# Grouped-query attention in a two-layer decoder: query and key weights centred on chip, probabilities and gated output split in token order and turned by transposing DMAs

## The chip, the cores and the metric

One Trainium2 (trn2) chip, one core of it. The metric is the device time of one whole execution of the program in microseconds; lower is better. Matrix products run on TensorE (PE; PEld is its loading of weights), elementwise work on VectorE (DVE), ScalarE (ACT) and GpSimd (POOL). SyncE (SP) issues the DMAs of the stage that changes.

## The reference

A two-layer pre-norm decoder on x of shape (16, 128, 512), f32: a quantised state-space mixer, a cross attention, a mixture of experts, then grouped-query attention (GQA), a latent cross attention and a gated feed-forward part, each added to x behind a layernorm. The change touches the fourth of the six parts alone:

```python
def _L1_attn_ref(x, w_qkv, w_o, q_norm_w, q_norm_b, k_norm_w, k_norm_b):
    qkv = x @ w_qkv.T
    qg, k, v = jnp.split(qkv, [2 * H * D, 2 * H * D + KV * D], axis=-1)
    q, gate = jnp.split(qg, 2, axis=-1)
    ...
    q = _layernorm(q, q_norm_w, q_norm_b)
    k = _layernorm(k, k_norm_w, k_norm_b)
    ...
    q = _rope(q, cos, sin)
    k = _rope(k, cos, sin)
    ...
    scores = jnp.where(causal[None, None], scores, -jnp.inf)
    attn = jax.nn.softmax(scores, axis=-1)
    out = jnp.einsum('bhqk,bhkd->bhqd', attn, v)
    out = out.transpose(0, 2, 1, 3).reshape(B, S, H * D)
    out = out * jax.nn.sigmoid(gate)
    return out @ w_o.T
```

H is 16 query heads, KV is 4 key and value heads, D is 128. The layernorms of q and k run over the 128 numbers of each head, so each head's mean is taken away first.

## The kernel before

**Stages.** The kernel runs one stage after another, with a barrier between. The GQA stage (`stage_gqa`, from L1749) begins with a layernorm of x (`stage_norm`, from L1097), which leaves the normalised x turned and split into two bf16 parts, `zh` and `zl`. Meanwhile GpSimd builds tables and splits the first set of weights into two bf16 parts in 8 pieces (`split_piece`: a copy to bf16 at L1785, a subtraction at L1787). A product of two split operands is three bf16 matmuls (`split_matmul`, L1092 to L1094).

**Units.** The main loop has 64 units: 4 sets (one key and value head with its 4 query heads) by 16 sequences of 128 tokens. SBUF holds two sets of split weights. The weights of the next set are loaded by SP at a set's start (L1777, L1779) and split by GpSimd one piece a step in the steps 8 to 15 of the set. The first projection of a set waits for the last piece.

**Order.** Each engine has a list of parts, each with a lag: in step i it does the part with lag l for unit i - l (`staggered`, L65), in the order of the list. Everything waits in that order. The lists are at L1919 (POOL), L1978 (ACT), L2075 (DVE) and L2153 (PE). For PE a step is: q projection of unit i; output product `wo` of i - 4; probability transposes `pT_t` (L2125) of i - 2; k and v projection of i; gate projection of i - 1; transposes of the rotated q and k (L2109, L2103) of i - 1; transposes `oT_t` of the gated output (L2142) of i - 3; product `pv` (L2134, f32, 4 heads) of i - 2; scores (L2117) with a mask product (L2118) of i - 1.

**The other engines, for a unit.** ACT copies q (L1929), k (L1934) and v (L1935) out of PSUM. DVE takes per-head statistics (L2022, then small operations to L2034), subtracts the mean (L2035), multiplies with the cosine table (L2040), adds the sine half that POOL made (L1908 makes it, L2043 adds it) and scales by 1/std (L2049; POOL makes 1/std by a power, L1913). Behind the scores DVE takes the row maximum (L2004, L2007), ACT the exponentials (L1960), DVE their sums (L2011). ACT copies the turned probabilities from PSUM (L1965). DVE scales the output and multiplies it by the gate (`normalise`, L1990). ACT rounds the turned output to bf16 (`o_high`, L1970) and DVE makes the low part (`o_low`, L1995). DVE adds the product to x (`residual`, L2000).

**The last set** (steps from 48 on) carries the next stage's layernorm along: `norm_stats` (DVE, L2057 to L2062, lag 5), `norm_root` (POOL, L1917), `norm` (DVE, L2068, lag 6), `norm_high` (ACT, L1976, lag 6), `norm_low` (DVE, L2073, lag 7). SP turns each of the 16 results with two transposing DMAs (L1886) as soon as its low part is there. ACT may round result t only when the DMAs of result t - 2 have landed:

```python
                def norm_high(i, s):
                    t = i - L
                    act.wait_ge(nz_ready, t + 1)
                    wait(act, turned[s], t // 2 * 32)
```

Of the kernel before, what the change touches and what calls it, by code (L numbers as in the profile page):

```python
# [10 lines left out]
ALU = mybir.AluOpType  # L11
# [8 lines left out]
P = 128  # L20
# [1076 lines left out]
def stage_norm(c, name, zh, zl, gate=None, rows=None, early_sync=None,  # L1097
               early_gpsimd=None, beside=None, z=None):
# [10 lines left out]
    with ExitStack() as tmp, nc.Block() as block:  # L1109
# [34 lines left out]
        def _(dve):  # L1144
            step = Steps(dve, steps)
            ln_stats_dve(dve, step, lambda t: at(c.X, t), c.st[:], c.var[:], std_ready, var_ready,
                         c.mean[:], c.rstd[:], NT, 1, LN_EPS)

# [600 lines left out]
def stage_gqa(c, d):  # L1749
# [15 lines left out]
    b_q, b_kv, b_g, b_qT, b_s, b_pT, b_o, b_out = (bank(c, b) for b in range(8))  # L1765
    with ExitStack() as keep:
# [7 lines left out]
        w_in, wh_ready, wl_ready = sem("w_loaded"), sem("wh_ready"), sem("wl_ready")  # L1774

# [15 lines left out]
        if True:  # L1791
# [9 lines left out]
            def prepare(g):  # L1801
# [18 lines left out]
                g.wait_ge(w_in, 32)  # L1820
# [3 lines left out]
            stage_norm(c, "n3", zh, zl, early_sync=first_loads, early_gpsimd=prepare, z=zr)  # L1824
# [7 lines left out]
        v = place([P, 4, DH1])  # L1832
        th = place([P, 4, 512])
# [6 lines left out]
        pT = place([P, 512])  # L1840
        o = place([P, 512])
        oh = place([P, 512], BF16)
        ol = place([P, 512], BF16)
        q_ps, kv_ps, g_ps, kT_ps, qT_ps, s_ps, pT_ps, pv_ps, oT_ps, wo_ps = (
            sem(x + "_psum") for x in ("q", "kv", "gate", "kT", "qT", "scores", "pT", "pv", "oT", "wo"))
        rq, rk, v_ready, th_ready, kT_ready, qT_ready, exp_ready, pT_ready, oh_ready = (
            sem(x + "_ready") for x in ("q_raw", "k_raw", "v", "tanh", "kT", "qT", "exp", "pT", "oh"))
        vs, var_ready, xc_ready, rc_ready, rot_sum, rot_ready, mx_ready, sum_ready, rs_ready, go, ol_ready, x_done = (
            sem(x) for x in ("var_steps", "var_ready", "centred", "cos_ready", "rot_sum", "rot_ready", "max_ready",
# [14 lines left out]
        NCUTS = [L + 4, L + 6, L + 8]  # L1864
# [4 lines left out]
        with nc.Block() as block:  # L1869
            @block.sync  # L1870
            def _(sp):
                for g in range(1, SETS):
                    sp.wait_ge(wl_ready, g * PIECES)
                    load_set(sp, g)
                e = latent_early(c)
                sp.wait_ge(wl_ready, SETS * PIECES)
                sp.dma_start(e["wqk"], d["w_qk"].rearrange("r (a h) n -> a r h n", a=2)).then_inc(first_l["wqk"], 16)
                sp.dma_start(e["wk"], d["w_kckv"].rearrange("h k d -> k h d")).then_inc(first_l["wk"], 16)
                sp.wait_ge(wo_ps, L)
                sp.dma_start(e["kv"], d["ctx"].rearrange("b t d -> t b d")).then_inc(first_l["kv"], 16)  # L1880
                sp.dma_start(e["tab"], d["rope_kv"]).then_inc(first_l["tab"], 16)
                sp.dma_start(e["wo"], d["w_lo"][0:WO_RING * P].rearrange("(h k) n -> k h n", k=P)).then_inc(first_l["wo"], 16)
                for t in range(NT):
                    sp.wait_ge(nl_ready, t + 1)
                    for j, ap in enumerate((zh, zl)):
                        sp.dma_start_transpose(ap[:, :, t * P:(t + 1) * P], zp[:, t % 2 * 2 + j, :]).then_inc(turned[t % 2], 16)  # L1886
                for x in first_l.values():
                    sp.wait_ge(x, 16)
                for x in turned:
                    sp.wait_ge(x, NT // 2 * 32)  # L1890

            @block.gpsimd
            def _(g):
                def piece(s, j, slot):
                    g.wait_ge(w_in, (s + 1) * 32)
# [6 lines left out]
                def sines(i, s):  # L1902
                    g.wait_ge(xc_ready, i + 1)
# [15 lines left out]
                staggered(g, U, [(0, root), (0, sines), (5, norm_root, last_set(5))]  # L1919
# [4 lines left out]
            def _(act):  # L1924
# [6 lines left out]
                def kv_copy(i, s):  # L1931
# [3 lines left out]
                    act.activation(at(v, i % 4), b_kv[:, DH1:2 * DH1], ACT.Copy).then_inc(v_ready, 1)  # L1935

                def tanh(i, s):
                    act.wait_ge(g_ps, i + 1)
                    wait(act, go, (i - 3) * HS)
                    act.activation(at(th, i % 4), b_g, ACT.Tanh, scale=0.5).then_inc(tanh_ready, 1)  # L1940
                    act.wait_ge(w_in, 32)
                    act.wait_ge(tanh_ready, i + 1)
                    act.activation(at(th, i % 4), at(th, i % 4), ACT.Copy, scale=0.5, bias=0.5).then_inc(th_ready, 1)

                def kT_copy(i, s):
                    act.wait_ge(kT_ps, i + 1)
                    wait(act, s_ps, i)
                    act.activation(kT[:], b_s[:, 0:P], ACT.Copy).then_inc(kT_ready, 1)
# [6 lines left out]
                def exp(i, s):  # L1955
                    act.wait_ge(nmx_ready, i + 1)
                    wait(act, pT_ps, i - 1)
# [4 lines left out]
                def pT_copy(i, s):  # L1962
                    act.wait_ge(pT_ps, i + 1)
                    wait(act, pv_ps, i)
                    act.activation(pT[:], b_pT, ACT.Copy).then_inc(pT_ready, 1)  # L1965

                def o_high(i, s):
                    act.wait_ge(oT_ps, i + 1)
                    wait(act, wo_ps, i)
                    act.activation(oh[:], b_out, ACT.Copy).then_inc(oh_ready, 1)  # L1970

                def norm_high(i, s):
# [793 lines left out]
```

## Time and profile before

| what | value |
|---|---|
| time, median of 3 runs | 3795.46 us (3794.69 to 3796.62) |
| the profiled execution's own time | 3796.0 us |
| its span, first to last instruction | 3794.0 us |
| mean granted TensorE clock | 0.913 |
| PE busy over the span | 3216.1 us (85%) |
| DVE busy over the span | 2807.8 us (74%) |
| ACT busy over the span | 1577.3 us (42%) |
| POOL busy over the span | 1781.7 us (47%) |

The span runs from the first to the last instruction; the own time also has what lies around them, 2 us. The shares are means over stages with different limits: the stage that changes has its layernorm from 1623 us on and its main loop from some 1670 to 2538 us of the span, and only rows from there tell what limits it.

### The profile page before, as it was taken

To read this page: it belongs to the slowest core of one execution; us is meant where nothing else is said; L and a number is where in the kernel's file an instruction comes from. 1 tells how busy PE (TensorE), PEld (TensorE's weight loads), DVE (VectorE), ACT (ScalarE), POOL (GpSimd) and SP (SyncE) were. 2 spreads that over 40 slices of the span, in tenths; PEclk is the share of its full clock that TensorE was granted. 3 is DMA by queue.
4 is the path that set the end of the run, shared out by engine and by line. 5 is a ranking of instruction groups with operands and counts; after the bars stand their busy time and mean duration, and the time that the engine had idled before them with its cause. 6 is when DMAs were issued, how large, how long until landed. Compare 5 with 4: busy or idle time off the path is not lost. (4 is left out here: it accounts for less than half of the span.)

```text
span 3794.0 us, 62184 instructions
## 1 busy us (share of the span) xinstructions
PE 3216.1 (85%) x17378; PEld 2004.7 (53%) x17378; DVE 2807.8 (74%) x4744; ACT 1577.3 (42%) x2750; POOL 1781.7 (47%) x1188
## 2 busy tenths in 40 slices
PE   2479975699899527669999999978999999978999
PEld 1168842588576414236565665644555555544444
DVE  5779966799777565278878797964877888885555
ACT  3567736677344212124343443433444444432111
POOL 1289942899501035254425253333666666651221
PEclk9689987899899558879999999977999999998999
DMA  3100011000100244220100002020000000000001
GB/s 125 45 1 1 0 45 45 1 0 0 56 22 15 106 150 132 64 82 1 39 0 31 8 0 68 17 52 20 12 11 11 11 11 11 6 20 25 25 25 44
DMA packets 74094, 126.67 MB, mean 33 GB/s; under 512 B 26878, under 2 KB 36590, under 8 KB 71186
## 3 DMA queue, kind: packets, MB, share of 16 engines
q1 hardware_dynamic: 68466, 116.92, 9.0%
q0 software_dynamic: 3920, 8.44, 1.1%
q8 instruction: 48, 0.79, 0.1%
q10 hardware_dynamic: 1616, 0.16, 0.0%
q14 instruction: 44, 0.36, 0.0%
HBM read 100.67 MB, written 20.64 MB: 32 GB/s over the span
## 5 line engine op out<-in xcount | busy, mean ns | idle before, releaser
L739 DVE TENSOR_TENSOR_SCAN X<-wq_in,pair 128x1024 f32<-128x1024 f32 x256 | 562.4, 2265 | 49.7 <-ACT wq_in L704 24.5
L781 POOL TENSOR_TENSOR X<-X,cbc 128x1024 f32<-128x1024 f32 x256 | 539.8, 2135 | 22.9 <-DVE X L739 20.1
L833 PE MATMUL pair<-X,ident_f 128*128 128x256 f32 x2048 | 486.8, 381 | 14.4 <-POOL X L781 14.4
L833 PEld LDWEIGHTS pair<-X,ident_f 128*128 128x128 f32 x2048 | 371.3, 191 | 64.9 <-POOL X L781 19.9
L704 ACT ACTIVATE wq_in<-dt,A 128x508 f32 (+1 forms) x512 | 325.3, 707 | 131.8 <-DVE X L739 131.6
L1092 PE MATMUL pair<-arena 128*128 128x512 bf16 (+1 forms) x960 | 364.8, 380 | 6.6 <-DVE arena L1995 2.3
L1093 PE MATMUL pair<-arena 128*128 128x512 bf16 (+1 forms) x960 | 364.6, 380 | 0.0
L1094 PE MATMUL pair<-arena 128*128 128x512 bf16 (+1 forms) x960 | 364.5, 380 | 0.0
L1913 POOL TENSOR_TENSOR arena<-arena,minus_half 128x5 f32<-128x5 f32 x64 | 103.2, 1613 | 482.8 <-DVE arena L2034 482.8
L2415 POOL TENSOR_TENSOR arena<-arena 128x512 f32<-128x512 f32 x192 | 241.6, 1272 | 152.8 <-DVE arena L2441 152.8
L1092 PE MATMUL pair<-arena,zh 128*128 (+2 forms) x768 | 268.1, 349 | 25.7 <-POOL arena L1787 23.4
L2421 POOL TENSOR_TENSOR arena<-arena 128x512 bf16<-128x512 f32 x192 | 222.2, 1158 | 116.9 <-ACT arena L2388 116.7
L1093 PE MATMUL pair<-arena,zh 128*128 (+2 forms) x768 | 268.4, 349 | 0.0
L1094 PE MATMUL pair<-arena,zl 128*128 (+2 forms) x768 | 268.1, 349 | 0.0
L2441 DVE TENSOR_TENSOR arena<-pair,arena 128x512 f32<-128x512 f32 x384 | 250.7, 682 | 6.3 <-PE pair L1094 4.6
L2450 DVE SCALAR_TENSOR_TENSOR X<-pair,arena,X 128x512 f32 (+1 forms) x256 | 190.5, 746 | 79.8 <-PE pair L1094 78.4
L822 PE MATMUL pair<-b_diag,dtuT 128*128 128x256 bf16 x1024 | 156.8, 277 | 13.7 <-DVE X L739 11.4
L1094 PEld LDWEIGHTS pair<-arena 128*128 128x128 bf16 (+1 forms) x960 | 94.1, 98 | 113.8 <-issue 1.0
L1092 PEld LDWEIGHTS pair<-arena 128*128 128x128 bf16 (+1 forms) x960 | 94.4, 98 | 109.7 <-issue 4.7
L1093 PEld LDWEIGHTS pair<-arena 128*128 128x128 bf16 (+1 forms) x960 | 94.1, 98 | 98.7 <-issue 1.6
L2577 POOL TENSOR_TENSOR ff_wh<-ff_wf,zero 128x1536 bf16<-128x1536 f32 x11 | 30.2, 2748 | 227.0 <-PE pair L1094 226.8
L1092 PE MATMUL pair<-zh,ff_wh 128*128 (+1 forms) x352 | 134.1, 381 | 1.8 <-PEq L1109 1.8
(394 smaller groups left out, 7474.3 us busy)
## 6 DMA issues: line engine op xcount, KB each, us to landing
arena<-in_w_qkv SPq DMA_DIRECT2D x4, 2560.0 KB, 9.0
ff_wf<-in_ff_w SPq DMA_DIRECT2D x11, 768.0 KB, 4.2
cbc<-c_rows SPq DMA_DIRECT2D x8, 1024.0 KB, 7.7
ex_wf<-in_ex_w SPq DMA_DIRECT2D x8, 1024.0 KB, 5.8
arena<-in_w_latent SPq DMA_DIRECT2D x16, 512.0 KB, 3.5
ex_kept<-kept_counts SPq DMA_DIRECT2D x7, 1024.0 KB, 7.9
expert_sums<-moe_zeros SPq DMA_DIRECT2D x1, 4864.0 KB, 14.7
w_in_f<-in_w_in SPq DMA_DIRECT2D x1, 4096.0 KB, 13.5
```

The lines of the kernel that those rows point to most:

```text
L704: ins = act.activation(out[:, :, n, 1:], src[:, :, 1:], ACT.Exp, scale=col(at(c.A, i), nq * SN + n))
L739: dve.tensor_tensor_scan(hst[:, k % RING, :], a, PR[k % 2][:], 0.0, ALU.mult, ALU.add).then_inc(h_ready, 1)
L781: g.tensor_tensor(hst[:, k % RING, :], hst[:, k % RING, :], cbc[:, nq, b0 * SN * P:(b0 + 2) * SN * P], ALU.mult).then_inc(hc_ready, 1)
L822: ins = pe.matmul(out[:, :, hh * HP:(hh + 1) * HP], dtuT[:, s, (b0 + b) * 2 + hh, :], bdiag[:, b0 + b, hh, nq * SN:(nq + 1) * SN, :], star ...
L833: ins = pe.matmul(out, c.ident_f[:], src[:, :, n, :], start=False, stop=(nq == NST // SN - 1 and p == 1 and n == SN - 1))
L1092: pe.matmul(out, lh, rh, start=start, stop=False)
L1093: pe.matmul(out, lh, rl, start=False, stop=False)
L1094: return pe.matmul(out, ll, rh, start=False, stop=stop)
L2415: g.tensor_tensor(A[:, n, :], A[:, n, :], B[:, n, :], ALU.add).then_inc(y_ready, 1)
L2421: g.tensor_tensor(yl[:, s * NQC + n, :], A[:, n, :], yh[:, s * NQC + n, :], ALU.subtract).then_inc(yl_ready, 1)
L2441: ins = dve.tensor_tensor(rows(buf[:, chunk, :]), src, repeated(tab[:, which, chunk, :], 4), ALU.mult)
L2450: dve.scalar_tensor_tensor(xt, b_out[j % 2], at(rsum, i % 4)[:, j:j + 1], xt, ALU.mult, ALU.add).then_inc(x_done, 1)
```

## The change

All in the GQA stage and the layernorm ahead of it:

- The means of q and k are taken out of the weights once: for each set DVE takes the mean over the 128 columns of each head from the f32 weights (`centre`: a sum, a scaling and a subtraction over 128 x 640, four times a set). The first set's are centred behind the statistics of the layernorm (`early_vector`), the others' in the steps 4 to 7 of the set before. GpSimd's splitting waits for the centring. The subtraction of the mean from q and k (L2035) and two small operations go; POOL's sine half and DVE's cosine product now wait for the copies alone.
- PE no longer turns the probabilities and the gated output. ACT rounds them to bf16 (`p_high`, `o_high`), POOL makes the low parts (`p_low`, `o_low`), and SP turns each by two transposing DMAs (`turn_p`, `turn_o`). DVE makes the low part of v from PSUM. `pv` becomes a split product: 12 bf16 matmuls of 128 columns for 8 f32 passes.
- Lags grow: `pv` and `normalise` 2 to 3, `residual` 4 to 5, the row maximum 1 to 2, the layernorm parts by one each. The scores have a PSUM bank of their own. `th`, the gate, has 2 buffers in place of 4.
- SP's list is written out by steps. In step n it turns the probabilities of n - 2, then the output of n - 3, then, from n = 57 on, the layernorm result n - 57.

```diff
+        def centre(dve, g, k):
+            cols = wf[:, k * QKV:k * QKV + H5 * DH1].rearrange("p (h n) -> p h n", h=H5)
...
+            dve.tensor_reduce(wmean, cols, AX.X, ALU.add).then_inc(wm_steps, 1)
...
+            dve.tensor_scalar(wmean, wmean, 1.0 / DH1, None, ALU.mult).then_inc(wm_steps, 1)
...
+            dve.tensor_tensor(cols, cols, spread(wmean, DH1), ALU.subtract).then_inc(centred, 1)
...
-                g.wait_ge(w_in, 32)
+                g.wait_ge(centred, KD)
...
+                def turn_p(i):
+                    sp.wait_ge(pl_ready, i + 1)
+                    wait(sp, pv_ps, i - 1)
+                    for src, dst in ((ph, pTh), (pl, pTl)):
+                        sp.dma_start_transpose(dst[:, i % 2], src).then_inc(p_turned[i % 2], 16)
+
+                def turn_o(i):
+                    sp.wait_ge(ol_ready, i + 1)
+                    wait(sp, wo_ps, i)
+                    for src, dst in ((oh, oTh), (ol, oTl)):
+                        sp.dma_start_transpose(dst, src).then_inc(o_turned[i % 2], 16)
...
+                for n in range(U + 9):
+                    if n % NT == 0 and n // NT + 1 < SETS:
+                        sp.wait_ge(wl_ready, (n // NT + 1) * PIECES)
+                        load_set(sp, n // NT + 1)
...
+                    if 0 <= n - 2 < U:
+                        turn_p(n - 2)
+                    if 0 <= n - 3 < U:
+                        turn_o(n - 3)
+                    if n >= L + 9:
+                        turn_z(n - L - 9)
...
+                def p_low(i, s):
+                    g.wait_ge(ph_ready, i + 1)
+                    g.tensor_tensor(pl, ex[:, s, :], ph, ALU.subtract).then_inc(pl_ready, 1)
+
+                def o_low(i, s):
+                    g.wait_ge(oh_ready, i + 1)
+                    g.tensor_tensor(ol, o, oh, ALU.subtract).then_inc(ol_ready, 1)
+
-                staggered(g, U, [(0, root), (0, sines), (5, norm_root, last_set(5))]
+                staggered(g, U, [(2, p_low), (0, sines), (0, root), (3, o_low), (6, norm_root, last_set(6))]
...
+                def p_high(i, s):
+                    act.wait_ge(exp_ready, (i + 1) * HS)
+                    wait(act, p_turned[1 - s], (i + 1) // 2 * 32)
+                    act.activation(ph, ex[:, s, :], ACT.Copy).then_inc(ph_ready, 1)
...
                 def o_high(i, s):
+                    act.wait_ge(go, (i + 1) * HS)
+                    wait(act, o_turned[1 - s], (i + 1) // 2 * 32)
+                    act.activation(oh, o, ACT.Copy).then_inc(oh_ready, 1)
...
-                staggered(act, U, [(2, exp), (0, q_copy), (2, tanh), (2, pT_copy), (0, kv_copy), (1, qT_copy), (1, kT_copy),
-                                   (3, o_high), (6, norm_high, last_set(6))], peel=4, cuts=NCUTS)
+                staggered(act, U, [(2, exp), (2, p_high), (0, q_copy), (0, kv_copy), (1, qT_copy), (1, kT_copy),
+                                   (3, o_high), (1, tanh), (7, norm_high, last_set(7))], peel=4, cuts=NCUTS)
...
+                def v_low(i, s):
+                    dve.wait_ge(v_ready, i + 1)
+                    dve.tensor_tensor(at(vl, i % 4), b_kv[:, DH1:2 * DH1], at(vh, i % 4), ALU.subtract).then_inc(vl_ready, 1)
...
-                    dve.tensor_tensor(heads(raw[:, s, :], H5), heads(raw[:, s, :], H5), spread(mu, DH1), ALU.subtract).then_inc(xc_ready, 1)
...
+                staggered(dve, U, [(2, shift), (1, rotate), (2, total), (5, residual), (2, recip), (8, norm_low, last_set(8)),
+                                   (0, stats), (0, v_low), (7, norm, last_set(7)), (6, norm_stats, last_set(6)), (3, normalise)]
...
                 def pv(i, s):
+                    pe.wait_ge(p_turned[s], (i // 2 + 1) * 32)
+                    pe.wait_ge(vl_ready, i + 1)
                     wait(pe, go, i * HS)
                     for h in range(HS):
                         hh = slice(h * P, (h + 1) * P)
+                        ins = split_matmul(pe, b_o[:, hh], (pTh[:, s, h, :], pTl[:, s, h, :]), (at(vh, i % 4), at(vl, i % 4)), True, True)
...
-                staggered(pe, U, [(0, q), (4, wo), (2, pT_t), (0, kv), (1, gate), (1, qT_t), (1, kT_t), (3, oT_t), (2, pv),
-                                  (1, scores)], peel=4)
+                staggered(pe, U, [(0, q), (0, kv), (3, pv), (1, gate), (1, qT_t), (1, kT_t), (4, wo), (1, scores)], peel=4)
```

## Rows read from the trace of the kernel before

**Rows 1.** Windows: a plain step, a step with a piece, steps 57 to 63, the tail

```profile
core 0: us, PE busy (x) PEld busy (x) DVE busy (x) ACT busy (x) POOL busy (x), PEclk, DMA share, GB/s
1757.67:1770.17 12.50, 12.50 (x80) 8.07 (x78) 9.62 (x30) 5.16 (x13) 3.61 (x4) 1.00 0.01 3
1770.17:1782.67 12.50, 12.50 (x79) 8.07 (x78) 11.37 (x30) 5.05 (x13) 6.29 (x5) 1.00 0.01 1
...
2404.30:2493.00 88.70, 88.70 (x552) 56.52 (x550) 83.37 (x253) 37.89 (x98) 29.02 (x29) 1.00 0.11 21
2493.00:2538.40 45.40, 23.76 (x111) 11.85 (x110) 29.57 (x76) 12.13 (x26) 6.76 (x9) 0.80 0.24 47
```

**Rows 2.** Timeline of PE in that plain step: start us, us, then the instruction

```profile
1763.28 0.27 PE L1092 MATMUL pair<-arena,zh 128*128 x1
...
1764.59 0.38 PE L1092 MATMUL pair<-arena,zh 128*128 x1
...
1767.18 0.60 PE L2109 MATMUL pair<-ident_f,arena 128*128 128x128 f32 x4
...
1767.73 0.60 PE L2142 MATMUL pair<-ident_f,arena 128*128 128x128 f32 x4
1768.17 1.06 PE L2134 MATMUL pair<-arena 128*128 x8
1769.06 1.06 PE L2117 MATMUL pair<-arena 128*128 128x128 f32 x8
```

**Rows 3.** Timeline of PE in the first stage: bf16 work of 128 columns, 16 in a row

```profile
228.39 1.06 PE L802 MATMUL pair<-ident_b,dtu_pieces 128*128 128x128 bf16 x16
229.28 0.60 PE L822 MATMUL pair<-b_diag,dtuT 128*128 128x256 bf16 x4
```

**Rows 4.** Groups by line from 1884 to 2298 us: count, busy us, mean ns, idle before

```profile
L1960 ACT ACTIVATE arena<-pair,arena 128x128 f32<-128x128 f32 x124 | 35.4, 369 | 88.5 <-DVE arena L2007 88.5
...
L2035 DVE TENSOR_TENSOR arena<-arena 128x640 f32<-128x640 f32 x31 | 25.4, 819 | 0.0
...
L1995 DVE TENSOR_TENSOR arena<-pair,arena 128x512 bf16<-128x512 f32 x31 | 21.4, 689 | 22.5 <-ACT arena L1970 22.5
...
L1965 ACT ACTIVATE arena<-pair 128x512 f32<-128x512 f32 x31 | 18.5, 597 | 29.7 <-PE pair L2125 29.7
```

**Rows 5.** Timeline of DVE and POOL as a piece is split

```profile
1770.73 1.68 POOL L1785 TENSOR_TENSOR arena<-arena,zero 128x896 bf16<-128x896 f32 x1
1771.10 1.34 DVE L2007 TENSOR_SCALAR arena<-arena 128x4 f32<-128x4 f32 x1
...
1772.49 1.89 POOL L1787 TENSOR_TENSOR arena<-arena 128x896 bf16<-128x896 f32 x1
1773.39 1.67 DVE L2040 TENSOR_TENSOR arena<-arena 128x640 f32<-128x640 f32 x1
```

**Rows 6.** One line of POOL in the next stage: ns min/median/max

```profile
L2421 POOL TENSOR_TENSOR arena<-arena x192: 1146/1158/1176, 2615.6 to 3375.4; 128x512 bf16<-128x512 f32 x192
```

**Rows 7.** Timeline of PE at the start of the second set

```profile
1866.53 0.60 PE L1092 MATMUL pair<-arena,zh 128*128 x1 [7.80 <-POOL arena L1787]
```

**Rows 8.** The transposing DMAs by line, and the issue of a plain load

```profile
L1886 SPq DMA_TRANSPOSE zh<-arena x16: 1189/1190/1325, 2393.0 to 2533.0; - x16
L1886 SPq DMA_TRANSPOSE zl<-arena x16: 1251/1267/1274, 2394.4 to 2534.3; - x16
...
DMA to landing us min/median/max: 2.4/2.5/2.6
...
1669.86 0.37 SPq L1777 DMA_DIRECT2D arena<-in_w_qkv  x1
```

**Rows 9.** Timeline of DVE in a late step: the carried layernorm

```profile
2482.77 0.98 DVE L2068 TENSOR_SCALAR arena<-X,ln_var,ln_rstd 128x512 f32 x1 [0.22 <-issue]
2483.67 0.68 DVE L2057 BATCH_NORM_STATS2 ln_stats<-X 128x6 f32 x1
...
2484.99 1.13 DVE L1990 SCALAR_TENSOR_TENSOR arena<-pair,arena 128x128 f32<-128x128 f32 x4 [0.17 <-issue]
```

More of the change, by code:

```diff
@@ L1763, in sem @@
         return c.sem("g1_" + s)
-    b_q, b_kv, b_g, b_qT, b_s, b_pT, b_o, b_out = (bank(c, b) for b in range(8))
+    b_q, b_kv, b_g, b_qT, b_s, b_kT, b_o, b_out = (bank(c, b) for b in range(8))
     with ExitStack() as keep:
@@ L1863, in stage_gqa @@
         L = U - NT
[L1864 removed]
+        NCUTS = [L + 6, L + 8]
         def last_set(lag):
@@ L2073, in norm_low, with next_centre @@
                     dve.tensor_tensor(zp[:, 2 * s + 1, :], zr[:, s, :], zp[:, 2 * s, :], ALU.subtract).then_inc(nl_ready, 1)
-                staggered(dve, U, [(1, rotate), (4, residual), (2, total), (0, stats), (3, o_low), (2, recip), (7, norm_low, last_set(7)),
-                                   (1, shift), (6, norm, last_set(6)), (5, norm_stats, last_set(5)), (2, normalise)],
-                          peel=4, cuts=NCUTS)
+                def next_centre(g):
+                    return lambda i, s: centre(dve, g, i - (g - 1) * NT - KD)
+                staggered(dve, U, [(2, shift), (1, rotate), (2, total), (5, residual), (2, recip), (8, norm_low, last_set(8)),
+                                   (0, stats), (0, v_low), (7, norm, last_set(7)), (6, norm_stats, last_set(6)), (3, normalise)]
+                          + [(0, next_centre(g), (lambda g: lambda i: (g - 1) * NT + KD <= i < (g - 1) * NT + 2 * KD)(g)) for g in range(1, SETS)],
+                          peel=4, cuts=[(g - 1) * NT + x for g in range(1, SETS) for x in (4, 6, 8)] + NCUTS)
             @block.tensor
@@ L2101, in kT_t @@
                     pe.wait_ge(rot_ready, (i + 1) * H5)
-                    wait(pe, exp_ready, i * HS)
-                    pe.transpose(b_s[:, 0:P], rot[:, s, 512:], c.ident_f[:]).then_inc(kT_ps, 1)
+                    wait(pe, kT_ready, i)
+                    pe.transpose(b_kT[:, 0:P], rot[:, s, 512:], c.ident_f[:]).then_inc(kT_ps, 1)
                 def qT_t(i, s):
@@ L2114, in scores @@
                     pe.wait_ge(kT_ready, i + 1)
+                    wait(pe, exp_ready, i * HS)
                     for h in range(HS):
@@ L2118, in scores @@
                     pe.matmul(b_s, c.ident_b[:], flat(mask[:]), start=False, stop=True, skip_group_check=True).then_inc(s_ps, 1)
-                def pT_t(i, s):
-                    pe.wait_ge(exp_ready, (i + 1) * HS)
-                    wait(pe, pT_ready, i)
-                    for h in range(HS):
-                        hh = slice(h * P, (h + 1) * P)
-                        ins = pe.transpose(b_pT[:, hh], ex[:, s, hh], c.ident_f[:])
-                    ins.then_inc(pT_ps, 1)
                 def pv(i, s):
-                    pe.wait_ge(pT_ready, i + 1)
-                    pe.wait_ge(v_ready, i + 1)
+                    pe.wait_ge(p_turned[s], (i // 2 + 1) * 32)
+                    pe.wait_ge(vl_ready, i + 1)
                     wait(pe, go, i * HS)
```

125 lines of the change are left out of this document (60 added, 65 removed).

## Prediction, on record before the changed kernel was seen

> **What bounds the kernel now.** I read the windows first, laid on single steps of the main loop. A plain step lasts 12.50 us and PE is busy for all of it, at full clock, with DVE at 9.62 us, ACT at 5.16 and POOL at 3.61 [rows 1]. So PE sets the pace and whatever leaves PE shortens the step, until something else ends last. A step with a piece lasts 12.50 us too, but DVE stands at 11.37 and POOL at 6.29. The timeline says why: a two-input DVE operation between SBUF tiles waits until POOL's operation ends (L2040: 1.67 us, of which 0.99 passes while L1787 is still running), and so does the small L2007 (1.34 us, released with L1785) [rows 5]. At a set's start PE sits idle for 7.80 us for the last piece [rows 7]. From step 57 to the end of step 63 seven steps take 88.7 us, 12.67 each, and the tail behind them 45.4 us with PE busy for half [rows 1].
>
> The sum is made against the profiled execution: 3796.0 us, with a span of 3794.0. It is 0.5 us above the median of 3795.46, so I add the differences to 3795.5.
>
> **Part 1, PE's work.** oT_t's four transposes cost 1768.17 - 1767.73 = 0.44 us, pT_t's four of the same shape as much. The f32 `pv` costs 1769.06 - 1768.17 = 0.89 us [rows 2]. The new `pv` is 12 bf16 passes of 128 columns. The nearest row has 16 of them between 228.39 and 229.28 us, 0.056 each [rows 3], so 0.67 us. Ends: 0.67, and 1.31, what 12 passes of 256 columns take in the k and v projection (1763.28 to 1764.59) [rows 2]. I take 0.67. PE's step becomes 12.50 - 0.88 - 0.22 = **11.4 us**, a gain of 1.1 a step.
>
> **Part 2, the others in a plain step.** DVE loses L2035 (0.82), `o_low` (L1995, 0.69) [rows 4] and some 0.3 of small operations, and gets v's low part, 128 columns from PSUM, some 0.3: 9.62 - 1.8 + 0.3 = 8.1 us. POOL gets two low parts of 1.16 [rows 6]: 3.61 + 2.3 = 5.9. ACT's work keeps its size (its two copies from PSUM become two roundings). If DVE waits once for `p_low` it is at 9.3, still below 11.4. The path from scores to scores of the next step (maximum 0.9, rotation 3.1, transposes 0.55, `wo` 2.6, scores 1.1, handoffs 0.3) is 8.5 us, or 9.7 with that wait. SP issues four transposes of 1.2 us, 5 of 11.4, landing 2.5 after issue [rows 8]; they are wanted most of a step later, so they cost nothing here. That cover would be gone with 6 us more of delay. Steps 4 to 56 are 53, of which 24 carry a piece. The other 29 give **-32 us**. Bounds: 0 if DVE and POOL take the 12.5 themselves, -32.
>
> **Part 3, steps with a piece (24).** Here POOL needs 6.29 + 2.3 = 8.6 us, and `o_low` now stands ahead of the piece in its list. `o_low` waits for `normalise`, DVE's last part. So the piece moves into the next step, onto the row maximum and the rotation, which PE's transposes of the same step wait for. The path of 8.5 us then gets up to 1.1 for the rest of `o_low`, 1.68 for L1785 and 1.9 for L1787: 13.1 us. In the steps before it ran behind the scores with PE's `q` and `wo` as cover. I take 13.0, +0.5 a step, **+12 us**. Bounds: -1.1 a step (-26) if the two engines slip past each other, +2 (+48) if `p_low` and the sine halves also get between DVE's operations. The Trainium skill (SBUF — State Buffer, Who interferes with whom) says that a DVE instruction with two SBUF inputs and a GpSimd one that reads SBUF exclude each other for the whole instruction; by it L2049 is held up as well, which no row here shows, and a step would go to 13.0 or more rather than near 12.
>
> **Part 4, centring.** One centring is a sum over 128 x 640, a small scaling and a subtraction: 0.82 for the last [rows 4], about as much for the first, 1.95 us in all. The first set's four stand ahead of the layernorm on DVE and ahead of POOL's splitting: 4 x 1.95 = **+8 us**, fully exposed. The other twelve fall into plain steps, 8.1 + 1.95 = 10.1 us of DVE under 11.4: 0, at most +6. In the first steps the sine half no longer waits for the statistics: **-3 us**. Set starts: `o_low` instead of the sine half is ahead of the last piece; 7.8 us before, 6 to 9 now: 0, bounds -5 and +9. SP loads the next set ahead of two turns there; they land some 14 us after the set's start and PE wants them at 15, so 0.
>
> **Part 5, the last set.** This term decides. In step n SP turns the layernorm result n - 57 only behind the turn of the output of n - 3. That one needs `o_low` and `o_high` of the same step. `norm_high` of that step is ACT's last part and waits for the landing of result n - 57. Queued behind it on ACT are the exponentials, the roundings and the copies of the next step, and DVE's sums and statistics wait for those, and `normalise` waits behind the statistics. That is a ring, once a step from 57 on:
>
> - `o_high` 0.6 [rows 4], `o_low` 1.2 [rows 6], handoffs 0.1;
> - three transposes issued ahead of the last one's own start, 3.8, and 2.5 to land [rows 8];
> - `norm_high` 0.6, exponentials 1.1 [rows 4];
> - DVE behind them: sums, residual, reciprocal, low part 2.0; statistics 1.9; v's low part 0.3; L2068 to the end of `norm_stats` 2.2 (2482.77 to 2484.99) [rows 9]; `normalise` 1.05: 7.4.
>
> Sum: **17.3 us** where 12.67 stood. Six rings from 57 to 63 are 104 us. In the tail two more rings without the statistics cost 14.8 each, the next 12.3, and from there to the last landing 22 us. From the start of step 57: 12.5 + 104 + 64 = 180 us, against 88.7 + 45.4 less the 2 us behind the last landing, 132: **+48 us**. Bounds: -7 + 10 = +3, if the ring is shorter than PE's step and only the longer chain of the tail is left; +60 if PE's idle gaps of some 6 us also put its clock at 1.2 GHz where it is waited for (the clock of the tail was 0.80 [rows 1]).
>
> A page speaks about the price of a turn. The trace has 1.19 to 1.27 us of SP's queue for a transpose and 0.37 for a plain load [rows 8]. The Trainium skill (Advanced Engine Details and Errata, X-Bar Transpose (TRN2)) says that transposing DMAs are as fast as regular ones. By it the ring would be 2.5 us shorter and the whole about 24 us less, near 3805; the rows are for this very tile shape, so that gets 1 in 50.
>
> **Sum:** -32 + 12 + 8 - 3 + 0 + 48 = +33. 3795.5 + 33 = **3828 us**, slower.
>
> **Rivals.**
>
> - *The late ring is not there* (the layernorm's turns land before ACT asks, and only the tail grows by 10), parts 2 to 4 as above: -32 + 12 + 8 - 3 + 3 = -12, **3784 us**. With the pieces free too: -50, **3746 us**, faster. The place is `norm_high` in steps 57 to 66; it decides from the point at which z's landing comes less than some 5 us behind `o_high`. For it: DMA share was 0.11 there and SP has room [rows 1]. Against it: SP works in order, and the four transposes alone take 6.3 us. 0.10 and 0.13.
> - *The ring is there but pieces cost nothing*: -32 - 26 + 8 - 3 + 48 = -5, **3790 us**, no change. For it: plain and piece steps were equal before [rows 1]. Against: POOL's 8.6 us and their new place. 0.12.
> - *DVE and POOL take over in plain steps too*: the two sine halves and `p_low` get between the five operations of L2049, the rotation ends 3 us later, and the path of 8.5 us grows to 12: half of part 2 is lost and pieces cost 1.5: +16 + 24 more, **3868 us**. 0.10.
> - *The forecast*, ring and pieces as summed: 0.53, with its own range 3803 to 3850; the page's shorter ring, 0.02, is slower too.
>
> About 0.2% (7.6 us) is what a measurement of this kernel can tell from no change. Slower: 0.53 + 0.10 + 0.02 = 0.65. Same: 0.12 and some of the 3784 and 3803 edges, 0.13. Faster: 0.22. The range reaches from 3778, which takes in the 3784 and 3790 cases, to 3862; outside stay the 3746 case and most of the 3868 one.
>
> **What would show it.** In the windows, plain steps of 11.4 us with PE busy for all of them; 12 to 13 us with a piece, DVE's L2040 or L2043 counterparts at 2 us and PE waiting for the rotation. The first split of POOL about 8 us later. In the last set steps of 17 us, ACT's `norm_high` waiting for the DMA into `zl` by some 5 to 6 us each, in the list of waits 40 to 60 us in all, and PE idle ahead of the scores. Steps 57 to 63 near 12 us, or that wait absent, would make the forecast wrong, and then the kernel is faster.

## The result, and the profile after

The changed kernel takes **3932.1 us** (median of 4 runs, 3930.2 to 3940.3) against 3795.1 for the kernel before beside it: 1.0364 times as long, 95% interval 1.0351 to 1.0377. That is 137 us slower, where +33 was forecast and the range ended at 3862. The direction was right, the size was not. The profiled execution has a span of 3931.7 us, 137.7 more than before.

First the windows of the changed kernel, with the same columns as [rows 1]: a plain step, a step with a centring, a step with a piece, the stretch around step 49, the seven late steps 58 to 64 (the window in [rows 1] is of 57 to 63), and the tail behind the last scores.

```profile
core 0: us, PE busy (x) PEld busy (x) DVE busy (x) ACT busy (x) POOL busy (x), PEclk, DMA share, GB/s
2396.00:2408.13 12.13, 11.57 (x76) 7.02 (x74) 10.60 (x27) 4.05 (x12) 4.34 (x4) 1.00 0.22 43
...
2187.79:2201.02 13.23, 11.79 (x77) 6.96 (x75) 12.95 (x31) 4.98 (x14) 5.42 (x5) 1.00 0.20 40
...
2047.71:2064.18 16.47, 13.48 (x76) 7.46 (x74) 13.25 (x27) 6.40 (x16) 11.16 (x9) 0.90 0.16 32
...
2339.00:2385.60 46.60, 14.74 (x96) 8.89 (x94) 12.15 (x35) 4.70 (x12) 4.91 (x5) 0.69 0.28 76
2495.80:2627.50 131.70, 90.64 (x497) 50.45 (x495) 85.29 (x228) 39.52 (x98) 49.75 (x42) 0.86 0.21 42
...
2627.50:2677.30 49.80, 15.87 (x63) 6.08 (x60) 19.29 (x49) 7.33 (x14) 6.36 (x9) 0.69 0.35 69
```

PE is no longer busy for the whole of a step. Who ends its idle time is in the list of PE's waits, from 1690 us, just ahead of the first scores, to the last scores (us in total, times, longest):

```profile
PE pair L1092 <- DVE X L2054: 68.8, 54, 6.8
PE pair L2164 <- DVE arena L2100: 53.3, 38, 2.4
PE pair L1092 <- DMA arena<-arena: 34.0, 2, 32.2
```

Line L2054 is the residual and L2100 the last operation of the rotation (L2049 before). The first two lines are DVE being late in nearly every step; the third is almost all one single wait, of 32.2 us.

Laid on the mask product that ends each step, the two traces give this balance (us; a step runs from one mask product to the next). The bubble at a set's end, PE waiting for the last piece, falls into the steps 16, 32 and 48, which have a row of their own:

| stretch | before | after | difference |
|---|---|---|---|
| first scores | 1686.9 | 1693.6 | +6.7 |
| filling the pipeline, steps 2 to 4 | 33.0 | 31.2 | -1.8 |
| 14 plain steps | 12.50 each | mostly 12.1 | -2.5 |
| 12 steps with a centring | 150.0 | 160.0 | +10.0 |
| the other 21 steps with a piece | 265.8 | 318.2 | +52.5 |
| steps 16, 32 and 48, with a piece and the bubble | 68.9 | 49.8 | -19.1 |
| steps 17 and 33 | | | -0.8 |
| step 49 | 12.5 | 46.2 | +33.7 |
| steps 58 to 64 | 89.4 | 131.7 | +42.3 |
| last scores to the end of the stage | 31.8 | 49.8 | +18.0 |

The stages behind have the same code and took 1.3 us less. Among the versions of the changed kernel below, they differ by up to 6 us and the first scores by up to 5 (1691.9 to 1696.8 us), although the edits are all in the main loop, so a difference of a few microseconds outside the steps means nothing. The bubble shrank from a wait of 7.80 us [rows 7] to 3.9, and the steps ahead of it grew by more: 2.5 us each.

**A plain step.** The timeline of DVE, POOL and PE in the first window (start us, us, the instruction, in brackets its wait):

```profile
2398.00 0.83 DVE L2094 TENSOR_TENSOR arena<-arena 128x640 f32<-128x640 f32 x1
2398.96 3.81 DVE L2100 SCALAR_TENSOR_TENSOR arena<-arena 128x128 f32<-128x128 f32 x5
2403.30 0.67 DVE L2054 TENSOR_TENSOR X<-X,pair 128x512 f32 x1
...
2399.20 1.16 POOL L1968 TENSOR_TENSOR arena<-arena 128x512 bf16<-128x512 f32 x1 [4.40 <-ACT arena L2019]
2400.33 2.03 POOL L1955 TENSOR_TENSOR arena<-arena 128x320 f32<-128x320 f32 x2
...
2399.78 0.22 PE L1092 MATMUL pair<-arena 128*128 x1
...
2400.45 0.38 PE L1092 MATMUL pair<-arena,zh 128*128 x1
...
2404.31 0.39 PE L1092 MATMUL pair<-arena 128*128 x1 [0.56 <-DVE X L2054]
```

The twelve passes of the new `pv` take 2399.78 to 2400.45, 0.67 us, as forecast. But five small operations of the rotation span 3.81 us, and in just that time POOL runs `p_low` (L1968) and both sine halves (L1955). Behind the rotation stand the sum (L2065) and the residual (L2054), and the residual is what `wo` on PE waits for. The path that sets the step is now: maximum 1.0 us (2396.08 to 2397.05), rotation 5.7, sum and residual 1.5 with the handoff to 2404.31, `wo` 2.6, scores 1.1: the 12.1 us of the step, where PE has 11.4 us of work.

**A step with a piece** (third window), the same engines:

```profile
2049.09 2.26 DVE L2091 TENSOR_TENSOR arena<-arena 128x640 f32<-128x640 f32 x1
2051.47 2.30 DVE L2094 TENSOR_TENSOR arena<-arena 128x640 f32<-128x640 f32 x1
2053.91 3.56 DVE L2100 SCALAR_TENSOR_TENSOR arena<-arena 128x128 f32<-128x128 f32 x5
...
2048.97 1.70 POOL L1800 TENSOR_TENSOR arena<-arena,zero 128x896 f32 x1
2050.86 2.24 POOL L1802 TENSOR_TENSOR arena<-arena  x1 [0.19 <-POOL arena L1800]
2053.06 1.73 POOL L1968 TENSOR_TENSOR arena<-arena 128x512 bf16<-128x512 f32 x1
2054.75 2.05 POOL L1955 TENSOR_TENSOR arena<-arena 128x320 f32<-128x320 f32 x2
...
2057.53 0.66 PE L2164 MATMUL pair<-ident_f,arena 128*128 128x128 f32 x4 [2.27 <-DVE arena L2100]
```

The step's rotation now meets five operations of POOL: the two of the piece (L1800, L1802) stretch L2091 and L2094 from 0.83 to 2.3 us, and `p_low` and the sines stretch L2100. The step lasts 16.47 us.

**Step 49.** SP's queue (start, and how long the entry held the queue; the turns land a little behind its end) and the first `pv` matmul behind it:

```profile
2337.95 0.69 SPq L1919 DMA_DIRECT2D arena<-in_w_qk  x1
...
2340.07 43.22 SPq L1900 DMA_TRANSPOSE arena<-arena  x2
...
2385.97 0.29 PE L1092 MATMUL pair<-arena 128*128 x1 [32.23 <-DMA arena<-arena]
```

SP loads the next stage's weight `w_qk` (2 MB) in step 48, as it did before. Now two turns stand behind it in the same queue, and their entry holds the queue for 43.2 us where it takes 2.5 elsewhere.

**The late ring.** One round of it, from `o_high` to the next `o_high`, on ACT, POOL, SP and DVE:

```profile
2572.45 0.63 ACT L2024 ACTIVATE arena<-arena 128x512 bf16<-128x512 f32 x1 [5.84 <-DVE arena L2044]
...
2573.15 1.16 POOL L1972 TENSOR_TENSOR arena<-arena 128x512 bf16<-128x512 f32 x1 [2.50 <-ACT arena L2024]
...
2574.34 2.50 SPq L1906 DMA_TRANSPOSE arena<-arena  x2
2576.88 1.26 SPq L1911 DMA_TRANSPOSE zh<-arena  x1
2578.18 1.27 SPq L1911 DMA_TRANSPOSE zl<-arena  x1
...
2580.73 0.63 ACT L2030 ACTIVATE arena<-arena 128x512 bf16<-128x512 f32 x1 [6.51 <-DMA zl<-arena]
2581.27 1.13 ACT L2014 ACTIVATE arena<-pair,arena 128x128 f32<-128x128 f32 x4
...
2582.43 0.69 DVE L2065 TENSOR_REDUCE arena<-arena 128x4 f32<-128x512 f32 x1 [4.88 <-ACT arena L2014]
...
2589.69 1.13 DVE L2044 SCALAR_TENSOR_TENSOR arena<-pair,arena 128x128 f32<-128x128 f32 x4 [0.22 <-issue]
...
2590.97 0.63 ACT L2024 ACTIVATE arena<-arena 128x512 bf16<-128x512 f32 x1 [6.33 <-DVE arena L2044]
```

The round takes 2590.97 - 2572.45 = 18.5 us, with the members that the prediction named, in its order. DVE's part, 2582.43 to 2590.97, is 8.5 us where 7.4 was forecast.

### The profile page after: what moved, and what is told of

It reads as the page before. It is cut to its first block and busy times, and to the rows that moved or that the text cites. A ratio compares the mean times of both kernels' runs of the same rounds, so it can differ in the third digit from the quotient of the medians.

```text
span 3931.7 us, 62137 instructions
## 1 busy us (share of the span) xinstructions
PE 3188.4 (81%) x17122; PEld 1944.1 (49%) x17122; DVE 2882.2 (73%) x4600; ACT 1581.9 (40%) x2750; POOL 1931.3 (49%) x1316
## 3 DMA queue, kind: packets, MB, share of 16 engines
q1 hardware_dynamic: 207730, 150.51, 13.2%
## 5 line engine op out<-in xcount | busy, mean ns | idle before, releaser
L1092 PE MATMUL pair<-arena 128*128 (+2 forms) x1216 | 425.3, 358 | 129.1 <-DVE X L2054 77.2
L833 PE MATMUL pair<-X,ident_f 128*128 128x256 f32 x2048 | 486.5, 381 | 14.4 <-POOL X L781 14.4
L1093 PE MATMUL pair<-arena 128*128 (+2 forms) x1216 | 424.6, 357 | 0.0
L1094 PE MATMUL pair<-arena 128*128 (+2 forms) x1216 | 423.8, 356 | 0.0
L2460 POOL TENSOR_TENSOR arena<-arena 128x512 bf16<-128x512 f32 x192 | 222.3, 1159 | 116.7 <-ACT arena L2427 116.7
L1092 PEld LDWEIGHTS pair<-arena 128*128 128x128 bf16 (+1 forms) x1216 | 121.7, 100 | 246.1 <-issue 142.6
L2100 DVE SCALAR_TENSOR_TENSOR arena<-arena 128x128 f32<-128x128 f32 x320 | 221.5, 755 | 4.4
L1968 POOL TENSOR_TENSOR arena<-arena 128x512 bf16<-128x512 f32 x64 | 85.4, 1335 | 192.4 <-ACT arena L2019 192.4
L1094 PEld LDWEIGHTS pair<-arena 128*128 128x128 bf16 (+1 forms) x1216 | 122.1, 100 | 116.8 <-issue 15.1
L1093 PEld LDWEIGHTS pair<-arena 128*128 128x128 bf16 (+1 forms) x1216 | 121.7, 100 | 100.8 <-issue 12.9
L822 PE MATMUL pair<-b_diag,dtuT 128*128 128x256 bf16 x1024 | 156.8, 277 | 13.8 <-DVE X L739 11.4
L1960 POOL TENSOR_TENSOR arena<-arena,minus_half 128x5 f32<-128x5 f32 x64 | 75.0, 1172 | 188.5 <-DVE arena L2086 188.5
```

Source lines behind the costliest of these rows:

```text
L833: ins = pe.matmul(out, c.ident_f[:], src[:, :, n, :], start=False, stop=(nq == NST // SN - 1 and p == 1 and n == SN - 1))
L1092: pe.matmul(out, lh, rh, start=start, stop=False)
L1093: pe.matmul(out, lh, rl, start=False, stop=False)
L1094: return pe.matmul(out, ll, rh, start=False, stop=stop)
L2100: dve.scalar_tensor_tensor(rot[:, s, hh], rc[:, hh], rstd[:, s, h:h + 1], RB[:, h, :], ALU.mult, ALU.add).then_inc(rot_ready, 1)
L2460: g.tensor_tensor(yl[:, s * NQC + n, :], A[:, n, :], yh[:, s * NQC + n, :], ALU.subtract).then_inc(yl_ready, 1)
```

## The experiments

The first four each alter one thing in the changed kernel. Their runs of the kernel before have a median of 3796.8 us. The theory: three separate costs, namely POOL's operations inside the rotation, the load ahead of the turns, and the ring through `norm_high`.

**1. `wqk_two`: the 2 MB load as two DMAs, one for each half of the partitions.**

```diff
-sp.dma_start(e["wqk"], d["w_qk"].rearrange("r (a h) n -> a r h n", a=2)).then_inc(first_l["wqk"], 16)
+for a in range(2):
+    sp.dma_start(e["wqk"][a * 64:(a + 1) * 64], d["w_qk"].rearrange("r (a h) n -> a r h n", a=2)[a]).then_inc(first_l["wqk"], 16)
```

> The changed kernel with one edit: the load of the latent stage's w_qk (2 MB, issued ahead of the turn of unit 46) is issued as two DMAs of 64 partitions each, in place of one DMA whose outermost dimension is 2. Theory: that one load moves at 48 to 56 GB/s for 43 us and the probability turns behind it on SP's queue wait for it, which is the 46.2 us step 49 of the changed kernel. With two loads it should be over in under 10 us: step 49 takes 12 to 20 us and the time falls by 26 to 34 us, to 3898 to 3906. Rival 1: the slow part is the load of w_kckv behind it (rows of 512 B): step 49 stays at 40 us or more and the time within 8 us of 3932. Rival 2: the turns were late for POOL's low part and not for the DMAs ahead: no change either.

3900.8 us (3897.9 to 3907.1), ratio 1.028 [1.0263, 1.0297]: 31 us less than the changed kernel. Step 49 falls from 46.2 to 11.4 us, while step 48 rises from 15.5 to 17.9. So the turns had waited for the load of `w_qk` ahead of them, and not for POOL or for the small load of `w_kckv`. What shortened the load is in the DMA view, first of the changed kernel from 2320 to 2400 us (DMA busy tenths and GB/s in slices of 2 us, then issues with KB each and us to landing):

```profile
DMA  5006000330593111111111111111111963330050
GB/s 118 14 0 129 2 0 0 66 70 16 161 309 120 49 49 49 66 49 49 57 57 49 49 66 49 49 57 57 49 47 50 82 136 62 66 66 0 0 114 17
...
arena<-in_w_qk SPq DMA_DIRECT2D x1, 2048.0 KB
...
arena<-in_w_kckv SPq DMA_DIRECT2D x1, 0.5 KB, 45.4
```

and of `wqk_two` in the same stretch:

```profile
DMA  2051003359998899903303323000336000425000
...
arena<-in_w_qk SPq DMA_DIRECT2D x2, 1024.0 KB, 10.0
```

As one DMA, whose access pattern has the 2 halves outermost, the load keeps about a tenth of the 16 DMA engines busy at some 50 GB/s. As two DMAs with the partitions outermost it fills them and lands in 10 us. The Trainium skill (DMA: Bandwidth & Descriptors, Why a DMA increments its semaphore by 16 and not by 1) says that such a DMA runs on the largest number of engines up to 16 that divides the slowest dimension of both sides, so on 2 of 16 here. The tenth in the slices agrees with that.

**2. `res_first`: the residual as DVE's first part of a step.**

```diff
-staggered(dve, U, [(2, shift), (1, rotate), (2, total), (5, residual), (2, recip), ...
+staggered(dve, U, [(5, residual), (2, shift), (1, rotate), (2, total), (2, recip), ...
```

> The changed kernel with one edit: on VectorE the residual of unit i - 5 stands first in the step, ahead of the row maximum and the rotation, and no longer behind the exponentials' sums. Theory: the output product of unit i - 4 waits for that residual (0.56 to 0.7 us of idle PE ahead of it in plain steps of 12.13 us whose PE work is 11.43). Plain steps fall to 11.4 to 11.7 us and the time by 15 to 35 us. Rival: the rotation, 3.8 us in place of 1.4 for its five last operations, binds PE's transposes just as late, so that plain steps stay above 12.0 us and the time changes by less than 10 us.

3928.9 us (3927.1 to 3930.9), ratio 1.0347 [1.033, 1.0364]: 3 us less by the medians, and the intervals of the two overlap. Most plain steps become 11.4 to 12.0 us, but the residual now delays the rotation: PE's waits for the rotation grow from 53.3 to 78.8 us, the steps with a centring from 160.0 to 164.6 us in all, step 54 from 13.4 to 15.6. Steps with a piece (365.1 after 368.0) and the late ones (124.4 after 131.7) are a little shorter, the tail is 4.7 longer. The 68.8 us in the list of waits under the residual's name were for the most part not the residual's own: it is the last thing behind the long rotation.

**3. `p_wait`: `p_low`, and with it the sine halves behind it in POOL's list, waits for the end of the rotation of the step.**

```diff
                     g.wait_ge(ph_ready, i + 1)
+                    g.wait_ge(rot_ready, min(i + 2, U) * H5 if isinstance(i, int) else (i + 2) * H5)
```

> The changed kernel with one edit: GpSimd's low part of the probabilities waits until VectorE has finished the rotation of the same step, so that neither it nor the sine halves behind it run beside the rotation's two-input operations. Theory: the three GpSimd operations get in between the five last operations of the rotation, one at a time (3.80 us for five that take 1.40 alone). Without them those five take 1.4 us, plain steps fall from 12.13 to 11.5 us, steps with a piece lose 1 to 2 us each, and the time falls by 30 to 60 us, to 3870 to 3900. Rival: the wait only moves the same exclusion to the statistics' small operations and delays the piece and the turns, so the time stays within 10 us of 3932 or rises.

3864.6 us (3861.9 to 3868.3), ratio 1.0178 [1.0161, 1.0195]: 68 us less, more than either theory had. Its trace shows the rotation and POOL one behind the other (timeline of DVE, then POOL, in a plain step):

```profile
1919.56 1.40 DVE L2101 SCALAR_TENSOR_TENSOR arena<-arena 128x128 f32<-128x128 f32 x5
...
1921.04 1.16 POOL L1969 TENSOR_TENSOR arena<-arena 128x512 bf16<-128x512 f32 x1 [4.13 <-DVE arena L2101]
1922.16 1.97 POOL L1955 TENSOR_TENSOR arena<-arena 128x320 f32<-128x320 f32 x2
```

The five operations take 1.40 us again, nearly all plain steps and those with a centring 11.40. The 21 steps with a piece take 273.1 us in place of 318.2, 13.0 each. In them the piece itself still stands beside the rotation (DVE, then POOL, in a step of 13.3 us):

```profile
2028.74 2.10 DVE L2095 TENSOR_TENSOR arena<-arena 128x640 f32<-128x640 f32 x1
2030.87 2.91 DVE L2101 SCALAR_TENSOR_TENSOR arena<-arena 128x128 f32<-128x128 f32 x5
...
2030.34 2.23 POOL L1802 TENSOR_TENSOR arena<-arena  x1 [0.19 <-POOL arena L1800]
```

An added wait made the kernel faster, since POOL had slack and the path through DVE's rotation had none. The late steps stay at 18 to 19.5 us and step 49 at 43.9: this cost is separate from the other two.

**4. `z_first`: SP turns the layernorm result as the first thing in its step.**

```diff
                 for n in range(U + 9):
...
+                    if n >= L + 9:
+                        turn_z(n - L - 9)
                     if 0 <= n - 2 < U:
                         turn_p(n - 2)
                     if 0 <= n - 3 < U:
                         turn_o(n - 3)
-                    if n >= L + 9:
-                        turn_z(n - L - 9)
```

> The changed kernel with one edit: in SP's step n the two turns of layernorm result n - 57 are issued first, ahead of the turns of the probabilities and of the output. Theory of the prediction, the ring: ScalarE's norm_high waits in steps 57 to 66 for a turn that stands behind the same step's output turn. Without it steps 58 to 64 fall from 17 to 20 us to about 13 each, the tail behind by some 10 us, and the time by 40 to 60 us, to 3872 to 3892. Rival: these steps are long for the exclusion between VectorE and GpSimd under the heavier VectorE list, and norm_high's wait is covered: they stay above 16 us and the time falls by less than 15 us.

3889.5 us (3887.1 to 3890.9), ratio 1.0245 [1.0228, 1.0263]: 43 us less. `norm_high`'s waits for `zl`, 48.2 us in 7 in the late steps of the changed kernel and 78.5 in 14 with the tail, are gone from the late steps; 14.4 us in 4 stay behind them. The late steps alternate between 16.0 and 11.5 us: the ring is cut. Of what remains of these seven steps, 95.2 us against 79.8 for PE's own work, experiment 5 shows that somewhat over half is the first cost: it has 86.8.

The next four ran beside a kernel before of 3795.5 us.

**5. `three`: the edits 1, 3 and 4 together.**

> The changed kernel with three of the edits together: w_qk loaded by two DMAs, the layernorm's turns first in SP's step, and the low part of the probabilities held until the rotation is done. If the three costs are separate places, their gains of 31.3, 42.7 and 67.6 us add up: 3932 - 142 = 3790 us, within 8 us, which is level with the kernel before or up to 0.3% faster. Rival: the late steps are bound twice, by the ring and by the exclusion, so that with the held low part the ring comes back (its turns start later in the step): late steps stay near 16 us and the time is 3800 to 3815.

3770.6 us (3770.6 to 3778.5), ratio 0.9938 [0.9924, 0.9951]. The three savings add up to 142 us and would give 3790.5; together they give 161.5. Until step 57 they add up within 1.1 us (103.3 against 70.2 + 34.2 by the traces). About 7 us more lie in the late steps, 11.9 to 12.9 us each, which need both the ring cut and the rotation freed: `p_wait` alone saved nothing there, `z_first` alone 37 us, both 45. Some 3 more lie in the tail. The other 10 lie in stages whose code is the same and between one execution and the next, and are scatter.

**6. `three_piece`: POOL splits the piece behind the sine halves, not behind `o_low`.**

```diff
-staggered(g, U, [(2, p_low), (0, sines), (0, root), (3, o_low), (6, norm_root, last_set(6))]
-          + [(0, next_weights(s), ...) for s in range(1, SETS)],
+staggered(g, U, [(2, p_low), (0, sines)]
+          + [(0, next_weights(s), ...) for s in range(1, SETS)]
+          + [(0, root), (3, o_low), (6, norm_root, last_set(6))],
```

> As the three edits together, and on GpSimd the piece of the next set's weights stands behind the sine halves, ahead of the root and of the output's low part. Theory: what remains of the steps with a piece (13.0 to 13.3 us against PE's 11.4, and 7 to 8 us of bubble with a slow clock behind it at each set's start) comes from the piece standing behind the output's low part, so that it runs over into the next step's row maximum and rotation. With the piece earlier these steps take 11.4 to 12.3 us and the bubble goes: 20 to 45 us less than the three edits alone, 3745 to 3775, faster than the kernel before. Rival: the piece now holds up the statistics' small operations and the root, DVE ends later and steps stay at 13 us or more: within 10 us of the three edits.

3740.6 us (3739.9 to 3741.6), ratio 0.9853 [0.9838, 0.9868]: 30 us less than `three`. Two windows, a step with a piece and step 49:

```profile
1982.76:1994.16 11.40, 11.40 (x76) 7.02 (x74) 10.88 (x28) 5.00 (x13) 9.02 (x8) 1.00 0.23 46
2240.20:2261.27 21.07, 14.04 (x76) 7.95 (x74) 9.24 (x27) 5.40 (x14) 5.90 (x6) 0.84 0.63 130
```

With POOL busy for 9.02 us of it, a step with a piece is as short as PE's work. What these 30 us had cost was not how much POOL does but when. The bubble at a set's end all but goes (20 to 21 us before, 12.6 to 13.1 now), and behind it a wait shows that it had covered: steps 17, 33 and 49, all 11.4 us in `three`, take 15.6, 14.1 and 21.1, with PE waiting for turns that stand behind loads.

**7. `three_piece_res`: the same with the residual first.**

> As the run before, and the residual stands first in VectorE's step. Theory: with the rotation no longer held up, PE's output product is not waiting for the residual in plain steps (11.4 us each already), and only late steps and steps with a piece can gain: 0 to 10 us less. Rival: residual first puts 0.6 us ahead of the row maximum where VectorE is late, and costs 0 to 15 us.

3745.6 us (3742.6 to 3747.5), ratio 0.9863 [0.9848, 0.9878]: 5 us more. In the second and third set the steps with a piece go from 11.4 to 12.3 us, since the rotation starts later.

**8. `centre_only`: the kernel before with the centring half of the change alone.** Probabilities and output are turned on PE as before; L2035 and its two small operations go, the four centrings a set come.

```diff
+            for k in range(KD):
+                centre(dve, 0, k)
...
-                    dve.tensor_tensor(heads(raw[:, s, :], H5), heads(raw[:, s, :], H5), spread(mu, DH1), ALU.subtract).then_inc(xc_ready, 1)
```

> The kernel before with the first half of the change alone: query and key weights centred on chip, the subtraction from q and k gone, the sine half freed from the statistics; probabilities and output are still turned by PE. Theory: PE's step of 12.50 us binds before and after, so plain steps stay at 12.50; 8 us more ahead of the first set (four centrings of 1.95 us), 1 to 3 us less in the first steps, and the 10 us bubbles at the set starts shrink by up to 3 us each, because the sine half is out of the chain ahead of the last piece: the time is 3790 to 3804. Rival: VectorE's own list was binding beside PE, and steps get shorter by 0.3 us or more: 3775 or less.

3788.4 us (3783.7 to 3789.8, 9 runs), ratio 0.9978 [0.9968, 0.9988]. Plain steps stay at 12.50 us, PE's own work. What is gained is in the steps with a piece, up to 13.1 us before and 12.50 now, and at the set ends, 22.9 before and 20.8 now. So centring alone does not lose; the 137 us come with the turning half, alone or together with the centring. No run has the turning half alone.

**9. `spread`: `three_piece` with the loads behind the turns of their step, `w_qk` in four of 32 partitions in the steps 48 to 51.** It asks what the 21.07 us of step 49 in `three_piece` are.

```diff
+                    if L <= n < L + 4:
+                        a, r = divmod((n - L) * 32, 64)
+                        sp.wait_ge(wl_ready, SETS * PIECES)
+                        sp.dma_start(e["wqk"][a * 64 + r:a * 64 + r + 32], d["w_qk"].rearrange("r (a h) n -> a r h n", a=2)[a][r:r + 32]).then_inc(first_l["wqk"], 16)
```

> The fastest version so far (three_piece, 3740.6 us) with SP's loads for the next stage put behind the turns of their step and cut into four of 32 partitions, one in each of the steps 48 to 51, the load of w_kckv in step 52. If SP's order is what still costs there, the 12.4 us entry of the queue ahead of the turn goes, PE's 7.03 us wait in step 49 with it, the step falls from 21.1 to some 12 us and the kernel becomes 8 to 10 us faster, near 3731. Rival: the wait is for the bandwidth of the loads and not for the place in the queue, or four small loads each hold up a turn by 3 us or more: then step 49 falls, steps 50 to 53 rise by as much, and the time stays within 3 us of 3740.6.

3734.2 us (3732.7 to 3740.3), ratio 0.9841 [0.9828, 0.9854]. The entries of SP's queue behind each quarter take 2.5 us, and step 49 takes 11.40. But the time fell by 6.4 us, less than the 8 to 10 expected, and by the traces only some 4 of them lie in the main loop. Step 54 rose from 13.2 to 19.1 us. SP's queue there (the three loads of step 53 begin with `ctx`), and the wait that it makes:

```profile
2293.20 0.82 SPq L1933 DMA_DIRECT2D arena<-in_w_kckv  x1
2294.47 1.50 SPq L1919 DMA_DIRECT2D arena<-in_ctx  x1
2296.01 3.28 SPq L1920 DMA_DIRECT2D arena<-in_rope_kv  x1
...
2299.90 5.58 SPq L1900 DMA_TRANSPOSE arena<-arena  x2
...
2310.44 0.28 PE L1092 MATMUL pair<-arena 128*128 x1 [5.25 <-DMA arena<-arena]
```

The load of `w_kckv`, put at the end of step 52, now runs straight into the three loads of step 53, which are still ahead of their turns: two turns that take 2.5 us elsewhere take 5.58. The same mistake in a second place. And there is a third, which no edit touched, at the start of a set, where the loads of the next one stand ahead of the turns:

```profile
1862.72 7.38 SPq L1900 DMA_TRANSPOSE arena<-arena  x2
```

This is the fastest of all the versions, 1.6% faster than the kernel before. Step 54 is 6 us longer than in `three_piece`, steps 17 and 33 are 15.9 and 14.0 us where their neighbours take 11.4; no run took these away.

## Why the prediction was wrong

**Part 1, PE's work: right.** 11.4 us a step, `pv` 0.67 us; the steps of `p_wait` and `three_piece` are 11.40 where nothing else is late.

**Part 2, plain steps: failed.** -32 us was forecast for 29 steps. Without step 49 the traces give -2.5, +10.0 for those with a centring, and -0.8: +7, a miss of 39. Two things in the path were wrong. It allowed one wait of 1.2 us for `p_low`; in fact `p_low` and both sine halves get between the five operations, which costs 2.4 us (3.81 against 1.40). And it left out that DVE's sum and residual now stand between the rotation and `wo`: 1.5 us where it had 0.55 for the transposes. The path is 12.1 us and not 9.7. The first of these was written down as a rival at 0.10, with a path of 12 us, and that is what came, but at a higher price than the rival's: it left half of the 32 us, and none of them came; it had 1.5 us for a step with a piece, and 2.5 came. That POOL gets in between the small operations of a group is what `p_wait` showed, by the return from 3.81 to 1.40 us; by that run it was worth 68 us in all, the largest of the costs. Centring itself was taken at 0. Its twelve steps took 10 us more than before, and 1.2 each more than the plain ones, because they were no longer bound by PE: in `p_wait` they take 11.40.

**Part 3, steps with a piece: its own mechanism right, the one it left to the bound came on top.** 13.0 us a step was forecast for the piece alone, up to 14.5 if `p_low` and the sine halves get in as well. They did: 15.2 in the 21 steps outside the set ends, +52.5 us. `p_wait`, which takes out `p_low` and the sine halves and leaves the piece where it was, gives 13.0, the forecast. `three_piece`, which moves the piece, gives 11.6. So both causes are shown, one by each run. The Trainium skill (SBUF — State Buffer, Who interferes with whom) says that a DVE instruction with two SBUF inputs contends with a GpSimd instruction that reads SBUF. The rows of the step with a piece agree: L2091 takes 2.26 us in place of 0.83 and ends 0.7 us behind L1800.

**Part 4, first set: as forecast, within the scatter; set starts: failed twice.** +8 and -3 were forecast for the start, +6.7 and -1.8 came, with 5 us of scatter in the first. For the bubble at the set starts 0 was forecast, with PE's wait at 6 to 9 us; it fell to 3.9 us, and the three set ends give -19. That hides more than a third of what the steps ahead of them lost. For SP's queue at a set's start the prediction looked at one load, that of the next set, and took 0. In the changed kernel that holds (steps 17 and 33 take 12.1 us). At the start of the last set it is another load: `w_qk`, which moved at some 50 GB/s in the trace before too, with `w_kckv` behind it landing after 45.5 us, where no turn stood behind it. It cost 34 us (31 by `wqk_two`).

**Part 5, the late ring: mechanism right, size at its upper bound.** Forecast 17.3 us a round and +48 in all; measured 15 to 20 a round, 18.8 in the mean, and +42 + 18 = +60, the upper bound given. `z_first` takes 43 us of it away by SP's order alone. The bound of +60 stood for a slow clock. PE's clock was indeed 0.86 over these steps and 0.69 in the tail, with PE busy 90.6 us for what is 7 x 11.4 = 80 at full clock. But PE is no member of the round shown above, in which the excess is DVE's, and no run shows that the clock cost anything here.

The misses are 39 in Part 2, 52.5 - 19.1 - 12 = 21 in the steps with a piece and the set ends together, 34 in step 49 and 12 in the ring; with the scatter outside the steps they make up the 105 us between forecast and result.

## What to carry to other kernels

When work moves from the bounding engine to POOL, DVE and a DMA queue, price the place in each list as well as the sum of each engine: here POOL's work cost next to nothing once it stood behind the rotation, and 68 + 30 us where it stood inside it. When a queue gets its first urgent entries, go through the entries ahead of them one by one and ask how long each really runs; a load that nobody waited for hides a bad access pattern until somebody does. When a row of steps is added up, look at its parts: here a gain of 19 us in three steps hid a third of a loss of 52 in the others. A long wait under one line's name is worth moving only if what stands ahead of that line isn't the cause.

## What the runs showed of the hardware

- Five back-to-back operations of DVE (128x128, L2100) took 1.40 us alone and 3.8 us with three POOL operations ready (1.16 us and two sine halves, 2.03 together), 3.6 with the piece before them: POOL got its turn between them, not behind the group.
- A turn of 128x512 bf16 took 1.25 to 1.27 us of SP's queue, in the ring and outside it; the entry of two turns behind a 2 MB load on few DMA engines took 43.2 us, behind the same load on all of them 12.1 us.
- PE's granted clock was 1.00 (2.4 GHz throughout) in the plain step shown, with one gap of 0.56 us, 0.90 in the step with a piece shown, with a gap of 2.27 us, and 0.86 over the late ones, with gaps up to 6.8 us. Below 1.00 a part of the time is at 1.2 GHz.

What stays open: why the late steps in `z_first` alternate between 16.0 and 11.5 us, and what holds those of the fastest versions at 11.9 to 12.9 us in place of 11.4. PE waits there for turns, in `three_piece` 3.9 us in four waits in the late steps and 14.5 in eight with the tail, but no run took these away. Nor was the turning half run without the centring.
